# The first three steps of a fused attention and feed-forward pipeline get their own banks, units and engine orders

### What does this kernel compute?

```python
def _layernorm(x, axis=-1, eps=1e-05):
    m = jnp.mean(x, axis=axis, keepdims=True)
    v = jnp.var(x, axis=axis, keepdims=True)
    return (x - m) / jnp.sqrt(v + eps)

# attention A: 16 heads of 64
q, k, v = map(to_heads, jnp.split(x @ w_qkv, 3, axis=-1))
q = jax.nn.softmax(q * SCALE, axis=-1)
k = jax.nn.softmax(k, axis=-2)
context = jnp.einsum('bnd,bne->bde', q, k)
out = jnp.einsum('bde,bnd->bne', context, v)      # back to (B, N, h * d)
return out @ w_out + b_out

# feed-forward, x_prev is x one token earlier
xr = mu_r * x + (1.0 - mu_r) * x_prev
xk = mu_k * x + (1.0 - mu_k) * x_prev
r = jax.nn.sigmoid(jnp.einsum('btc,dc->btd', xr, W_r))
k_act = jnp.square(jax.nn.relu(jnp.einsum('btc,dc->btd', xk, W_k)))
out = r * jnp.einsum('btc,dc->btd', k_act, W_v)

# attention B: 16 heads of 8, q and k rotated by position
scores = jnp.einsum('bhqd,bhkd->bhqk', q, k) / math.sqrt(HEAD_DIM)
ctx = jnp.einsum('bhqk,bhkd->bhqd', jax.nn.softmax(scores, axis=-1), v)
return jnp.einsum('bld,ed->ble', ctx, W_O)        # ctx as (B, L, D_MODEL)

# the block
x = x + attn_a(_layernorm(x)); x = x + ffn(_layernorm(x))
x = x + attn_b(_layernorm(x)); x = x + ffn(_layernorm(x))
```

### What does the change do?

In the prologue VectorE makes its small constants before anything else and does the low halves of the weights and the flag ahead of the wait for the small weights; ScalarE squares each weight half right after it copies it; GpSimd clears the tiles of values at the end of step 0 and not in the prologue. Steps 0 to 2 get a function of their own on each of four engines. In them the outcome of A goes to banks 4 and 6 in place of 5 and 7, B's projections alternate between banks 7 and 4, the three layer norms are applied by ScalarE, from a shift that VectorE makes, and the pieces stand in another order, among them the row norms' maxima behind the splits of queries and keys. In the full steps the maxima also go behind these splits; step 3 has three small edits (a wait of its own, the place of one rsqrt, a wait in front of the outcome of A).

The diff, cut to its core. The helpers with a new `bank`, `banks` or `mid` argument only take the bank number from it.

```diff
@@ -219,15 +220,19 @@
 
 
 
-        Places = namedtuple("Places", "h1T h3T pb hT1 k1 r1 kT qT v1")
+        Places = namedtuple("Places", "c1 T M Y h1T h3T pb hT1 k1 r1 kT qT v1 mid")
 
         def places(i):
 
             if i <= 2:
-                return Places(h1T=8, h3T=3, pb=4, hT1=10, k1=12, r1=13, kT=13, qT=14, v1=15)
+                return Places(c1=11, T=3, M=5, Y=6, h1T=9, h3T=5, pb=6, hT1=12, k1=15, r1=15, kT=15, qT=15, v1=15, mid=6)
             if i == 3:
-                return Places(h1T=5, h3T=3, pb=4, hT1=8, k1=10, r1=11, kT=12, qT=13, v1=14)
-            return Places(h1T=5, h3T=0, pb=3, hT1=7, k1=9, r1=10, kT=11, qT=12, v1=13)
+                return Places(c1=8, T=2, M=3, Y=4, h1T=5, h3T=3, pb=4, hT1=8, k1=10, r1=11, kT=12, qT=13, v1=14, mid=5)
+            return Places(c1=8, T=2, M=3, Y=4, h1T=5, h3T=0, pb=3, hT1=7, k1=9, r1=10, kT=11, qT=12, v1=13, mid=5)
+
+        def filling(i):
+
+            return i <= 2
...
@@ -434,18 +439,54 @@
             pool.affine_select(out=negmask, in_=negmask, compare_op=ALU.not_equal, fill=-1.0,
                                base=0, pattern=[[-1, PAIRS], [0, P]], channel_multiplier=1).then_inc(const_ok.sem, 1)
             split_h1(0, 0)
-            for t in range(2):
-                pool.memset(v32[t][:, :, :, :], 0.0).then_inc(const_ok.sem, 1)
-            pool.wait_ge(const_ok.sem, 10)
-            for t in range(2):
-                pool.memset(v32[t][:, :, :, DB:DB + 1], 1.0).then_inc(const_ok.sem, 1)
+
+            def clear_values():
+                for t in range(2):
+                    pool.memset(v32[t][:, :, :, :], 0.0).then_inc(v0_ok.sem, 1)
+                pool.wait_ge(v0_ok.sem, 2)
+                for t in range(2):
+                    pool.memset(v32[t][:, :, :, DB:DB + 1], 1.0).then_inc(v0_ok.sem, 1)
+
+            def filling_step(i, p):
+                a, s, l = i, i - 1, i - 2
+                if at_batch(i, 0):
+                    rsqrt_var(0, 1)
+                if at_batch(i, 1):
+                    pool.wait_ge(b_ok.sem, 4)
+                if there(l):
+                    rsqrt_var(2, l)
+                if there(s):
+                    add_bias(s)
+                q_hats(a, 0)
+                if i >= 1:
+                    rsqrt_var(0, a + 1)
+                q_hats(a, 1)
+                if there(s):
+                    rsqrt_var(1, s)
+                if there(l):
+                    hold(pool, p_ev, l)
+                    rope_by_cos(att[0], l)
+                    rope_by_sin(att[0], l)
+                q_hats(a, 2)
+                split_h1(a + 1, 1 - p)
+                q_hats(a, 3)
+                if there(s):
+                    square(ffn[0], s)
+                if there(l):
+                    v_copy(att[0], l, p)
+                    squares(l)
+                if at_batch(i, 0):
+                    clear_values()
 
             def fused(i, p):
                 a, s, l, b, e = i, i - 1, i - 2, i - 3, i - 4
                 A, S, L, B, E = (there(t) for t in (a, s, l, b, e))
                 z, f1, f2 = att[0], ffn[0], ffn[1]
-                if at_batch(i, 1):
-                    pool.wait_ge(b_ok.sem, 5)
+                if filling(i):
+                    filling_step(i, p)
+                    return
+                if at_batch(i, 3):
+                    rsqrt_var(2, l)
                 if S:
                     add_bias(s)
...
@@ -511,7 +552,8 @@
             with pool.If(pool.value_load(bounded_a[0:1, 0:1], min_val=0, max_val=1) == 1):
                 iterations(pool, fused)
             with pool.Else():
-                pool.wait_ge(b_ok.sem, 5)
+                clear_values()
+                pool.wait_ge(b_ok.sem, 4)
                 for j in range(NB):
                     guarded_a(j)
                     if there(j + 1):
...
-            def ln3_norm(j):
-                _, _, _, rs = stats[3]
-                hold(act, shift_ok, j)
+            def ln_apply(n, j, src, dst):
+                hold(act, shift_ok[n], j - 1 if n == 0 else j)
                 for c in range(NC):
-                    act.activation(hn2[:, c, :], x3[:, c, :], ACT.Identity, bias=shift3[:, c:c + 1], scale=rs[:, c:c + 1])\
-                       .then_inc(ln[3].sem, 1)
+                    act.activation(dst[:, c, :], src[:, c, :], ACT.Identity, bias=shifts[n][:, c:c + 1],
+                                   scale=stats[n][3][:, c:c + 1]).then_inc(ln[n].sem, 1)
+
+            def ln1_apply(j):
+                hold(act, h1_T, j - 1)
+                ln_apply(0, j, xa, h1)
 
             def relu(f, j):
...
@@ -605,7 +650,6 @@
                 act.wait_ge(arrived.sem, 16)
                 act.activation(wqk_hi[:, halves_of[n]], wqkv_raw[:, halves_of[n]], ACT.Copy, scale=scale)\
                    .then_inc(w_hi.sem, 1)
-            for n, scale in ((0, SCALE_A), (1, 1.0)):
                 for b in range(2):
                     at = n * INNER + b * N
                     act.activation(w_sq[n][b], wqkv_raw[:, at:at + N], ACT.Square, scale=scale)\
@@ -615,20 +659,54 @@
             def value_weights(n):
...
+            def filling_step(i, p):
+                a, s, l = i, i - 1, i - 2
+                S, L = there(s), there(l)
+                at, f1 = places(i), ffn[0]
+                if at_batch(i, 1):
+                    act.wait_ge(b_ok.sem, 4)
+                for n in range(16):
+                    exp_half(a, n, True)
+                    if at_batch(i, 0) and n == 1:
+                        value_weights(0)
+                        value_weights(1)
+                    if at_batch(i, 0) and n == 3:
+                        ln1_apply(1)
+                    if L and n == at.T:
+                        ln_apply(2, l, x2, h3)
+                    if S and n == at.T:
+                        t_copy(s, (4, at.mid))
+                    if S and n == at.M:
+                        m_copy(s, at.mid)
+                    if L and at.pb <= n < at.pb + 2:
+                        for c in (2 * (n - at.pb), 2 * (n - at.pb) + 1):
+                            p_copy(l, c, (7, 4)[c % 2])
+                    if S and n == 7:
+                        ln1_apply(a + 1)
+                    if n == at.h1T:
+                        h1_copy(a + 1, 1 - p)
+                    if S and n == 11:
+                        ln_apply(1, s, x1, hn1)
+                    if S and n == at.hT1:
+                        scale_mu(f1, s, at.mid)
+                    if S and n == at.k1:
+                        relu(f1, s)
+                        hold(act, f1["x"], s - 1, 1)
+                        gates(f1, s)
 
             def fused(i, p):
                 a, s, l, b, e = i, i - 1, i - 2, i - 3, i - 4
...
                 A, S, L, B, E = (there(t) for t in (a, s, l, b, e))
...
-            def ln3_shift(j):
-                _, mom, _, rs = stats[3]
-                hold(dve, ln[3], j, NC + 4)
-                hold(dve, rstd[3], j)
-                dve.scalar_tensor_tensor(shift3[:, :], mom[:, 0, :], -1.0, rs[:, :], ALU.mult, ALU.mult)\
-                   .then_inc(shift_ok.sem, 1)
+            def ln_shift(n, j):
+                _, mom, _, rs = stats[n]
+                hold(dve, ln[n], j, NC + 4)
+                hold(dve, rstd[n], j)
+                dve.scalar_tensor_tensor(shifts[n][:, :], mom[:, 0, :], -1.0, rs[:, :], ALU.mult, ALU.mult)\
+                   .then_inc(shift_ok[n].sem, 1)
 
             def ln1_stats(j):
...
@@ -882,33 +960,35 @@
                 hold(dve, z["x3_ok"], j)
                 ln_stats(n, j, x3)
...
 
+            dve.wait_ge(const_ok.sem, 4)
+            dve.tensor_copy(ones_col[:, :], one[:, :]).then_inc(ones_ok.sem, 1)
+            dve.tensor_copy(ones8[:, :], ones8f[:, :]).then_inc(b_ok.sem, 1)
             ln1_stats(0)
             ln1_norm(0)
+            for n, scale in ((0, SCALE_A), (1, 1.0)):
+                cols = slice(n * INNER, (n + 1) * INNER)
+                dve.wait_ge(w_hi.sem, n + 1)
+                dve.scalar_tensor_tensor(wqk_lo[:, cols], wqkv_raw[:, cols], scale, wqk_hi[:, cols].bitcast(F32),
+                                         ALU.mult, ALU.subtract).then_inc(w_lo.sem, 1)
+
+            dve.wait_ge(w_norm_ps.sem, 1)
+            dve.reduce_max(w_norm[:, :], PS[0:1, 0:2, :].rearrange("p a n -> p (a n)"), AX_X).then_inc(a_known.sem, 1)
+            dve.wait_ge(a_known.sem, 1)
+            dve.tensor_scalar(bounded_a[:, :], w_norm[:, :], REACH ** 2 / D, None, ALU.is_lt).then_inc(a_known.sem, 1)
             dve.wait_ge(w_in.sem, 16 * 10)
             for u in range(2):
                 dve.tensor_copy(wo_perm[:, 64 * u:64 * u + 64].rearrange("p (j e d) -> p j e d", j=4, e=2),
                                 raw7[:, 6, 64 * u:64 * u + 64].rearrange("p (e j d) -> p j e d", e=2, j=4))\
                    .then_inc(wo_ok.sem, 1)
-            dve.wait_ge(const_ok.sem, 4)
-            dve.tensor_copy(ones_col[:, :], one[:, :]).then_inc(b_ok.sem, 1)
```

(196 more changed lines are left out.)

53 lines of the change are left out of this document (22 added, 31 removed).

### Where does the old version spend its time?

One profiled execution on the slowest core, in us unless ns is written; L12 is line 12 of the kernel. 1 busy time (PEld: TensorE's weight loads), 2 busy tenths in 40 slices (PEclk: granted clock), 3 DMA queues, 4 the chain that ended last, 5 costly groups with the idle time before them and its releaser, 6 DMA issues.

```text
span 1086.2 us, 21449 instructions
## 1 busy us (share of the span) xinstructions
PE 977.4 (90%) x8311; PEld 537.0 (49%) x8311; DVE 620.6 (57%) x1508; ACT 779.6 (72%) x905; POOL 420.5 (39%) x306
## 2 busy tenths in 40 slices
PE   3786798999999999999999999999999999999983
PEld 2565443545455454545455454545455454443322
DVE  4467644656675655656675655656675645564221
ACT  2343467787878687787878688787878687789861
POOL 3453534252625343352625344352625343223000
PEclk9899899999999999999999999999999999999985
DMA  5011121222223131222223131222222131322300
GB/s 152 20 31 49 50 80 38 70 68 72 75 59 98 54 97 37 72 68 69 78 60 97 55 97 36 73 65 72 75 60 88 51 90 37 96 66 84 83 24 15
DMA packets 61938, 72.25 MB, mean 67 GB/s; under 512 B 12289, under 2 KB 38786, under 8 KB 61826
## 3 DMA queue, kind: packets, MB, share of 16 engines
q1 hardware_dynamic: 61826, 70.75, 22.3%
HBM read 16.19 MB, written 20.97 MB: 34 GB/s over the span
## 4 chain that ended last, share of the span: by engine, by line
PE 66%; ACT 14%; DVE 12%; issue 4%; POOL 2%; SPq 1%; DMA 0%; ACTq 0%; DVEq 0%; POOLq 0%
PE PS L1279 17%; PE PS L1096 7%; PE PS L1235 6%; PE PS L1098 5%; PE PS L1097 5%; PE PS L1091 4%; ACT work L539 4%; PE PS L1152 4%; PE PS L1196 3%; PE PS L1203 3%; PE PS L1173 3%; ACT hn L567 2%; PE PS L1190 2%; ACT work L544 2%; ACT work L546 2%
## 5 line engine op out<-in xcount | busy, mean ns | idle before, releaser
L539 ACT ACTIVATE work<-PS 128x2048 f32<-128x2048 f32 x208 | 390.6, 1878 | 0.5 <-PE PS L1235 0.4
L533 ACT ACTIVATE work<-PS 128x512 f32<-128x512 f32 x256 | 152.6, 597 | 206.2 <-PE PS L1098 203.4
L1279 PE MATMUL PS<-work,v 128*32 128x512 f32 x2048 | 275.5, 610 | 2.8 <-DVE U L866 2.3
L375 POOL TENSOR_TENSOR rs<-ve,half_neg 128x4 f32<-128x4 f32 x64 | 65.3, 1020 | 368.1 <-DVE ve L724 368.1
L388 POOL TENSOR_TENSOR work<-work,q_rcp 128x1024 f32<-128x1024 f32 x64 | 121.8, 1903 | 173.0 <-DVE q_rcp L776 172.9
L1096 PE MATMUL PS<-wqk,h1h 128*128 128x512 f32 x256 | 123.0, 481 | 27.4 <-ACT gate L577 13.4
L1235 PE MATMUL PS<-q_st,k_st 32*128 32x512 f32 x832 | 105.6, 497 | 0.2
L1098 PE MATMUL PS<-wqk,h1l 128*128 128x512 f32 x256 | 102.8, 401 | 0.0
L1097 PE MATMUL PS<-wqk,h1h 128*128 128x512 f32 x256 | 102.4, 400 | 0.0
L773 DVE TENSOR_REDUCE q_sum<-work 128x16 f32<-128x1024 f32 x64 | 77.7, 1213 | 26.9 <-ACT work L533 26.7
L1152 PEld LDWEIGHTS PS<-work 128*64 128x64 f32 x2048 | 66.1, 140 | 47.3 <-ACT work L533 32.8
(11 more groups left out here) (144 smaller groups left out, 1667.7 us busy)
## 6 DMA issues: line engine op xcount, KB each, us to landing
qkv_scratch<-qkv_sb SPq DMA_DIRECT2D x16, 768.0 KB, 3.6
k_st<-k_hi SPq DMA_DIRECT2D x128, 64.0 KB, 2.1
k_st<-k_lo SPq DMA_DIRECT2D x128, 64.0 KB, 2.1
q_st<-q_hi SPq DMA_DIRECT2D x128, 64.0 KB, 2.1
q_st<-q_lo SPq DMA_DIRECT2D x128, 64.0 KB, 2.1
xa<-in_attn_a_x SPq DMA_DIRECT2D x16, 256.0 KB, 3.0
xr<-in_attn_a_x SPq DMA_DIRECT2D x16, 256.0 KB, 2.7
x_scratch<-x SPq DMA_DIRECT2D x16, 256.0 KB, 2.1
```

Of the source, the lines that this page charges most:

```text
L375: pool.tensor_tensor(rs[:, :], ve[:, :], half_neg[:, :], ALU.pow).then_inc(rstd[n].sem, 1)
L533: act.activation((EQ, EK)[r // 2][c % 2][:, (r % 2) * 512:(r % 2) * 512 + 512], PS[:, bank, :], ACT.Exp)\
L539: act.activation(probs[n % 2], PS[:, 0:4, :], ACT.Exp).then_inc(z["s_exp"].sem, 1)
L1279: mm = pe.matmul(PS[32 * h:32 * h + 32, 6, :], v_flat[p][:, kc, at:at + 32], probs[n % 2][:, h, :], start=(n % 8 == 0), stop=(n % 8 == 7), ...
```

### How fast was the old version?

| what | before |
|---|---|
| median time of 3 runs | 1088.46 us (1088.19 to 1089.76) |
| the profiled execution's own time | 1087.98 us |
| its span | 1086.2 us |
| TensorE matmul busy | 977.4 us (90%) |
| VectorE busy | 620.6 us (57%) |
| ScalarE busy | 779.6 us (72%) |
| GpSimd busy | 420.5 us (39%) |
| chain that ended last | PE 66%, ACT 14%, DVE 12%, issue 4%, POOL 2% |

### Did it help?

Change in run time: -2.4%.

The kernel after took 1062.53 us (median of 4 runs, 1062.14 to 1063.09) against 1088.33 us before (1086.96 to 1089.76): 25.8 us less, a ratio of 0.9763 (95% interval 0.9746 to 0.9780). The span of the profiled execution fell from 1086.2 to 1059.8 us.

What follows compares the result with a forecast made beforehand. TensorE was taken to wait on VectorE and GpSimd chains before step 3; savings of 6.5 (prologue), 6, 2 and 15.5 us (steps 0 to 2) sum to 30, less 2 for stalls: 1060.5 us, range 1050 to 1075.

Steps and rivals of the forecast that it cites:

- What bounds the kernel there: Prologue and steps 0 to 2: no engine full; TensorE, in fixed order, stands still behind chains through VectorE and GpSimd.
- Prologue, 6 to 7 us: Before the first projection: constants first, memsets later, no wait for small weights; start near 15 us instead of 21.84.
- Steps 0 and 1: First two filling steps: step 0 to take 21 us instead of 26.8, step 1 27 us instead of 29.1.
- Step 2: Third filling step: 35 us instead of 50.6, with norms on ScalarE, two banks for the projections and maxima last.
- Taking the maxima behind the splits: In step 2 the second transposes waited 6.26 us behind norm maxima and key split; maxima last helps shorten the step.
- The slow norm beside GpSimd: In step 2 three hn pieces took 4.79 us beside GpSimd; norms on ScalarE help shorten the step.
- The second bank for B's projections: In step 2, two banks for the projections are part of the shortening to 35 us; no share of their own.
- the waits for GpSimd's scaling: Waits of 8.0 us in four places, said to shrink but partly stay.
- One for one to the end: From step 3 on TensorE and ScalarE are nearly full, so time saved before 128.32 us should reach the end.
- The margin of 2 us: Taken off the summed saving of 30 us, for new stalls at the crowded end of each step.
- The stall that it named: The squaring for the last feed-forward product now stands behind the fourth scaling, so waits for GpSimd's scaling partly stay.
- The other side: Slower, chance 0.04: maxima behind the splits delay row sums in 14 full steps by over 2 us each, giving 1092 us.

### Why was the prediction right?

The forecast was 1060.5 us, faster, within 1050 to 1075; the kernel took 1062.5.

**The main cause.** The kernel got 25.8 us faster because TensorE, which takes its work in a fixed order, waits less in the steps that fill the pipeline and starts them earlier, and that comes almost wholly from the order in which the other engines serve it. With the new prologue and the new orders, but the layer norms on VectorE and the PSUM banks of A's outcome and of B's projections as before, the kernel took 1064.75 us against 1089.75, a ratio of 0.9766 where the whole change has 0.9763. The prologue alone on the old kernel gave 0.9930, 7.6 us (5.0 to 10.1); the remaining 18 us or so are put down to the orders of the steps. Two things in that remainder were not separated: the orders from each other, but for the maxima, and the bank of the first feed-forward layer in steps 0 to 2, which stayed 6 in this run and is 7 in the old kernel. In the old kernel's trace TensorE's waits that this bank could have removed are small (0.2 us for the split of the queries, which read bank 7).

**What bounds the kernel there.** The prediction said that in the filling steps no engine is full and TensorE stands behind chains through VectorE and GpSimd. It held: TensorE's waits in steps 0 to 2 fell from 29.0 to 13.6 us, and 26.1 of the 29.0 us had ended with VectorE or GpSimd.

**Prologue, 6 to 7 us.** It was blamed on a wait for all weights and on a cast of 4.69 us (4.76 in the timeline) beside GpSimd's memsets. The first projection moved from 21.84 to 14.94 us, 6.9 us. The cause was tried by itself: with the memsets alone moved away the cast took 1.28 us, the first projection came 3.2 us earlier, and the kernel took 3.8 us less (2.3 to 5.4). The other 3.7 us of the start come from the rest of the new order, which was tried only as a whole (first projection at 14.59 us in the old kernel with the full prologue). The cast took 4.76 us beside the memsets, 1.28 us beside one other operation of GpSimd of 1.26 us, and 0.31 us after the change, beside one of 0.28 us. By the Trainium skill, "SBUF — State Buffer", section "Who interferes with whom", VectorE and GpSimd share a pair of ports, and a cast can be among the operations that need it. The three durations of this cast agree.

**Steps 0 and 1.** 21 and 27 us were forecast; they took 20.5 and 27.8. With the norms and banks undone they took 21.9 and 29.0 us (29.1 in the old kernel), so as far as single executions show, step 0 shrank by the orders and the small gain of step 1 came with norms and banks.

**Step 2.** 35 us was forecast for 50.6; it took 36.2. Its reasons were of unequal weight. Taking the maxima behind the splits, alone on the old kernel, cut TensorE's wait for the key split from 6.26 to 0.81 us and the step by 7.2 us, half of what the whole change took from it. The kernel took only 3.2 us less, as the scores of step 3 then waited 2.48 us for a transfer and step 4 grew by 1.4 us. The slow norm beside GpSimd, 4.79 us for three pieces, was the weaker one: put back on VectorE with the norms of all three steps, in the kernel after, it took 5.50 us for its four pieces and the kernel only some 3 to 5 us more, half of it in step 2. The second bank for B's projections and the other banks for A's outcome, undone together, cost 1.5 to 2 us. With norms and these banks both undone step 2 took 37.9 us, so they are worth 1.7 us of it and the other orders, beside the maxima, about 5.5, from single executions. The prediction named maxima, norms and banks for the step's gain, and of the rest only that the waits for GpSimd's scaling would shrink; it gave the other orders no share of their own. In the old kernel the context's normalisation stood behind a layer norm (TensorE waited 3.6 us for it, now 1.0), and row sums and scalings came late (8.0 us of waits in steps 0 to 2, now 1.9).

**One for one to the end.** The prediction held that time saved before step 3 would reach the end in full, as TensorE and ScalarE are nearly full from there on. TensorE is, with about 96 us busy in 100; ScalarE is not, with about 78. The start of step 3 moved by 28.9 us, where 30 was forecast, and the end by 26.4. Step 4 took 63.0 us and not 61.6, because the moved maxima make a layer norm late and TensorE waits 1.75 us for it and not 0.31. All five kernels that have the maxima behind the splits take 63.0 us for step 4, the three that do not 61.5 or 61.6. The later full steps pass the lead on, 61.0 us each in both; it was 27.5 us at the start of step 5, 28.2 at the last sum over a context, and 1.8 us went behind that. Of these, 1.1 went across a stretch at a granted clock of 0.90 to 0.93 between 915 and 935 us, where the old kernel had 1.00 beside the same waits. The margin of 2 us that the prediction took off, for new stalls at the crowded ends of the steps, came out about right, in part by luck: 1.4 us is such a stall, though in step 4, and the rest goes mostly with the clock. The stall that it named, the squaring behind the fourth scaling, costs 5.6 us of waits, and these were already inside the step lengths.

**What the prediction left out: the clock.** In steps 0 to 2 TensorE was busy 79.6 us before and 73.3 us after with the same matmuls. The granted clock was 0.87 in step 0 and 0.90 in step 2 before, 1.00 and 0.98 after, so that before, more of the products ran at 1.2 GHz. Beside the 15.4 us of waits that went, this gave 6.3 us. How much of it the removed waits brought is not shown: in the old kernel with the new prologue alone the waits stayed, and TensorE was busy 83.0 us in these steps in the profiled execution, so a stretch at the lower clock also falls differently from kernel to kernel. In the kernel after such a stretch stands at the end of step 2: TensorE had been idle for 3.82 us up to 97.63 us, and a product then took 0.63 us that takes 0.39 at the full clock. "TensorE: Matmul & The Clock Gate" of the Trainium skill, section "What's actually happening", puts the gate's setting down to how busy the engine has been recently; this stretch agrees. Why the clock fell between 915 and 935 us no run here shows: the waits in front, 0.64 and 0.41 us, are the same in the old kernel, which kept 1.00.

**The other side.** The prediction saw a slower kernel, 1092 us, if the moved maxima delayed the row sums of the full steps by over 2 us in each of 14. (14 times 2 us only cancels the forecast gain of 28; 1092 needs 2.25 us.) They cost 1.4 us once, in step 4, and nothing in the steps of 61.0 us.

### What carries over to other kernels?

In the filling of a pipeline, where no engine is full, write down for the engine with the fixed order what it waits for at each place, and bring the release forward on the other engines: here that was worth about 18 us, and the moves to other units and banks little on top. A link taken out of a chain alone can give less than its wait (3.2 us for a wait shorter by 5.5), since the next one, here a transfer, is close behind. Work moved behind a release stands in front of the next one: the maxima freed 7.2 us in step 2 and cost 1.4 us in step 4. Sum what goes into one change by whole step lengths, and expect a microsecond or two of it to be lost behind them, to such a wait or to the clock.

### What did the runs show of the hardware?

A small operation of VectorE can be held for as long as GpSimd's. In step 2 of the kernel after, the shift of 128x4 values took 2.28 us while GpSimd made its product with the cosines; the same operation takes 0.15 us elsewhere. The first row is VectorE's, the second GpSimd's:

```profile
79.93 2.28 DVE L816 SCALAR_TENSOR_TENSOR shift<-mom,rs 128x4 f32<-128x4 f32 x1 [1.19 <-POOL rs L380]
```

```profile
79.79 2.40 POOL L406 TENSOR_TENSOR mask_cos<-qkv_sb,cos_t 128x1024 f32<-128x1024 f32 x1
```

So the part of a layer norm that stayed on VectorE was still held up there, only for less time than the four pieces (5.94 us before).

The same program differed from run to run with the mean granted clock: the old kernel with its maxima moved took 1081.72 us at a clock of 0.981 and 1090.27 us at 0.970. A difference of 3 us between two variants needs several runs of each, and a single profiled execution may show none of it.
